# Sending wo whole behind wv, and each slice of wf behind a landed k transpose

**Trace summary.** The page is one execution under the profiler, slowest core; times in us unless marked ns, Lnnn a source line. Parts: engine busy times, 40 slices in busy tenths (PEclk is TensorE's granted clock), DMA queues, the critical chain, the costliest instruction groups (busy, mean ns, idle before and its releaser), DMA issues.

```text
span 726.6 us, 13664 instructions; the slowest of 8 cores (705.8 to 726.6 us)
## 1 busy us (share of the span) xinstructions
PE 639.6 (88%) x4626; PEld 302.9 (42%) x4626; DVE 465.8 (64%) x691; ACT 353.8 (49%) x566; POOL 63.1 (9%) x115
## 2 busy tenths in 40 slices
PE   3888372789999999999999999999999999987782
PEld 1333141344444444444444444444444444433331
DVE  4166262386777777777777777777777777773451
ACT  3237161369555555555555555555555555541120
POOL 5001020100000000000000000000000000000000
PEclk9999597799999999999999999999999999997997
DMA  8999999754777789566885669977889955554432
GB/s 171 176 188 126 161 162 109 158 112 79 161 160 160 111 153 181 128 148 148 148 129 153 156 150 160 160 160 160 124 143 158 176 130 130 115 108 98 102 72 87
DMA packets 184500, 101.90 MB, mean 140 GB/s; under 512 B 167024, under 2 KB 167280, under 8 KB 184432
## 3 DMA queue, kind: packets, MB, share of 16 engines
q1 hardware_dynamic: 165888, 42.82, 43.2%
q0 software_dynamic: 18544, 58.20, 32.7%
HBM read 53.81 MB, written 16.78 MB: 97 GB/s over the span
## 4 chain that ended last, share of the span: by engine, by line
PE 74%; DMA 13%; DVE 5%; issue 2%; ACT 2%; SPq 2%; POOL 1%; DVEq 0%; ACTq 0%; POOLq 0%
PE R L156 67%; DMA wv<-wvT 6%; DMA kT<-phi 3%; DMA lnAT<-lnA 3%; PE R L207 2%; PE R L234 2%; PE R L226 1%; PE kva L244 1%; DVE bn L430 1%; DMA lnBT<-lnB 1%; SPq L875 1%; SPq L876 1%; DMA xs<-x 1%; ACT qk L698 1%; DVE rot L493 1%
## 5 line engine op out<-in xcount | busy, mean ns | idle before, releaser
L156 PE MATMUL R<-wq,lnAT 128*128 128x512 bf16 x464 | 107.6, 386 | 13.6 <-DMA lnAT<-lnA 13.6
L156 PE MATMUL R<-wo,YT 128*128 128x512 bf16 x512 | 117.5, 383 | 2.1 <-DVE xr L547 1.1
L156 PE MATMUL R<-wf,lnBT 128*128 128x512 bf16 x448 | 105.8, 391 | 10.9 <-DMA lnBT<-lnB 6.7
L156 PE MATMUL R<-wk,lnAT 128*128 128x512 bf16 x464 | 107.2, 385 | 0.0
L156 PE MATMUL R<-wv,lnAT 128*128 128x512 bf16 x464 | 104.9, 379 | 0.0
L477 DVE TENSOR_TENSOR rot<-qk,tabS_s 128x2048 bf16<-128x2048 bf16 x32 | 39.2, 1225 | 57.1 <-ACT qk L683 56.6
L715 ACT CAST Asb<-R 128x512 bf16<-128x512 f32 x128 | 65.9, 610 | 18.8 <-PE R L207 18.8
L677 ACT CAST qk<-R 128x512 bf16<-128x512 f32 x64 | 36.8, 588 | 76.4 <-PE R L156 70.9
L156 PEld LDWEIGHTS R<-wo,YT 128*128 128x128 bf16 x512 | 48.2, 99 | 60.7 <-issue 5.2
L156 PEld LDWEIGHTS R<-wf,lnBT 128*128 128x128 bf16 x448 | 44.7, 100 | 66.7 <-issue 17.3
L156 PEld LDWEIGHTS R<-wq,lnAT 128*128 128x128 bf16 x464 | 43.7, 99 | 64.8 <-issue 16.9
(11 more groups left out here) (74 smaller groups left out, 656.8 us busy)
## 6 DMA issues: line engine op xcount, KB each, us to landing
xs<-x POOLq DMA_DIRECT2D x30, 512.0 KB, 7.8
xr<-x POOLq DMA_DIRECT2D x29, 512.0 KB, 4.7
out<-xr POOLq DMA_DIRECT2D x29, 512.0 KB, 5.6
wq<-wqT POOLq DMA_DIRECT2D x4, 512.0 KB, 16.4
wk<-wkT POOLq DMA_DIRECT2D x4, 512.0 KB, 26.4
wv<-wvT POOLq DMA_DIRECT2D x4, 512.0 KB, 36.0
wo<-woT POOLq DMA_DIRECT2D x4, 512.0 KB, 11.2
wf<-wfT POOLq DMA_DIRECT2D x4, 512.0 KB, 13.7
```

The lines of the kernel that those rows point to most:

```text
L156: m = pe.matmul(bank(b), lhs[:, k, :], w[:, k * D + half * 512:k * D + half * 512 + 512], start=(k == 0), stop=(k == 7))
```

**Timings so far.**

| what | value |
|---|---|
| time, median of 3 runs | 724.02 us (722.32 to 724.94) |
| the profiled execution's own time | 728.16 us |
| its span on the slowest core | 726.6 us |
| TensorE busy | 639.6 us (88%) |
| VectorE busy | 465.8 us (64%) |
| ScalarE busy | 353.8 us (49%) |
| DMA traffic of that core | 101.90 MB, mean 140 GB/s |
| chain that ended last | TensorE 74%, DMA 13%, VectorE 5% |

**Task.**

```python
# per sequence: x is (4096, 1024) float32; 16 heads of 64
n = layernorm(x)
q, k, v = n @ Wq.T, n @ Wk.T, n @ Wv.T
q, k = phi(rope(q)), phi(rope(k))            # phi(z) = elu(z) + 1
# causal linear attention, with K_sum and KV summed over the rows so far
KV    = KV + k_t[:, None] * v_t[None, :]
K_sum = K_sum + k_t
y_t   = (q_t @ KV) / max(q_t . K_sum, 1e-6)
x = x + y @ Wo.T
x = x + layernorm(x) @ sign(Wf).T
```

**Patch.** GpSimd's list of loads is put in another order and given other waits. All four slices of wo are issued without a wait behind the loads of x of chunks 4 and 5, which stand behind wv. The loads of x of chunk 6, of the residual rows of chunk 0 and of x of chunk 7 follow. The first three slices of wf wait for the k transposes of chunks 2, 3 and 4 to have landed, the fourth for that of chunk 5, inside the loop. The load of x of chunk 8 and of the residual rows of chunk 1 stand behind the third slice of wf. `slot(c)` is the count that a transpose's semaphore has when the transpose of chunk c has landed.

```diff
             load_x(4)
             load_x(5)
 
-            gp.wait_ge(p_v, 6)
-            load_w(wo, wo_d, "wo", 0)
+            for a in range(WS):
+                load_w(wo, wo_d, "wo", a)
             load_x(6)
-            gp.wait_ge(p_k, 8)
-            load_w(wo, wo_d, "wo", 1)
-            gp.wait_ge(p_v, 8)
-            load_w(wo, wo_d, "wo", 2)
+            load_r(0)
             load_x(7)
-            gp.wait_ge(p_q, 10)
-            load_w(wo, wo_d, "wo", 3)
-            load_r(0)
-            gp.wait_ge(p_v, 10)
-            load_w(wf, wf_d, "wf", 0)
+            for c in (2, 3, 4):
+                gp.wait_ge(d_kT[c % 2], slot(c))
+                load_w(wf, wf_d, "wf", c - 2)
             load_x(8)
-            gp.wait_ge(p_k, 10)
-            load_w(wf, wf_d, "wf", 1)
             load_r(1)
-            gp.wait_ge(p_v, 12)
-            load_w(wf, wf_d, "wf", 2)
-            gp.wait_ge(p_k, 12)
-            load_w(wf, wf_d, "wf", 3)
             for i in range(I0, N + 7):
                 if has(i + 3):
                     load_x(i + 3)
                 if i - 4 < N - 3:
                     load_r(i - 4)
+                if i == I0:
+                    gp.wait_ge(d_kT[1], slot(5))
+                    load_w(wf, wf_d, "wf", 3)
                 c = i - 7
```

**Predicted.** Where the change acts, the kernel was taken as bound by DMA transposes sharing the transfer engines with weight loads. The terms -12 - 2 + 2 + 2 gave -10 us, so 714 us, between 706 and 724 us.

**After the run.** The kernel now needs 1.0% less time.

The changed kernel takes 717.63 us (median) against 724.02 us, a ratio of 0.9895 with a 95% interval of 0.9851 to 0.994: about 1% faster. The spans of the eight cores were 705.8 to 726.6 us before and are 704.8 to 715.2 us after; their mean fell from 715.2 to 709.0 us.

A forecast was written before the change was run, and what follows sets the result against it.

The forecast's parts named there:

- 12 of the 15.11 us as saved: At TensorE's second stall, before chunk 3's kT: most of the wait goes, 12 us saved, one wf slice still sharing.
- 2 us from a TensorE clock that falls less often: In the matmuls behind the second stall: TensorE's clock falls less, so about 2 us are saved with that stall.
- I add 2 us to the first stall.: At the wait for chunk 4's normalised rows: wo's last slice and chunk 0's residual rows ahead of it cost 2 us.
- The way to a slower kernel that the forecast had named: Wo's run holds chunk 4's transpose, chunk 0's kT 10 us longer; second stall moves to chunk 4's kT; some 729 us.
- the slices of wf behind each kT meet later transposes: Behind kT, wf's slices now meet the transposes of chunks 4 and 5, at an estimated cost of 2 us.

**Why the prediction was right in direction and too large.**

The forecast was 714 us, 10 us less than before; the gain was 6.4 us, from 724.02 to 717.63 us.

**The main cause of the gain was the one named: TensorE no longer waits for the k transposes of chunks 2 and 3, 13.0 us in the mean of the cores.** Before, slices of wf and residual rows went out beside the q and k transposes of these chunks, and TensorE waited 8.6 to 21.3 us for them on every core, 15.11 us on the slowest. The change lets a slice of wf go only when a k transpose has landed, and that wait is gone: chunk 3's k transpose (kT) took 4.8 us from issue to landing instead of 22.61 us. With wf held back and wo left as it was, the kernel took 710.05 us, 0.988 of the time before (0.9815 to 0.9944), as much as the whole change gives; with wo sent early and wf left as it was it took 721.81 us, a ratio of 1.0024 (0.9987 to 1.006).

**Term by term.** The forecast took 12 of the 15.11 us as saved, because one slice of wf could still share; all of it went. It took 2 us from a TensorE clock that falls less often. This was not earned on the slowest core: the sets of sixteen projection matmuls that took longer than the 3.63 us of the full clock took 6.02, 5.92 and 5.30 us before (core 0) and 5.77, 5.30, 5.11 and 5.58 us after (core 3), 6.4 and 7.2 us too much in all. Over the eight cores these sets took 5.4 us too much in the mean before and 4.2 us after, so 1.2 us were earned there.

**The step that failed first: "I add 2 us to the first stall."** The first stall was taken to stay at the transpose of chunk 4's rows, and only wo's last slice and the residual rows were counted as new ahead of it, with room in the transfer engines for part of them. But the other three slices moved too, to right behind wv, and all four landed between 59 and 70 us. The room was narrow as well: in the kernel before the engines' busy share was 0.71 from 58 to 62 us, and in the next two stretches 1.06 and 1.54 (stretch: us, busy per engine (count), TensorE clock, DMA share, GB/s):

```profile
62.00:66.00 4.00, 3.04 (x30) 1.50 (x29) 3.69 (x4) 2.47 (x6) 0.71 (x1) 1.00 1.06 227
66.00:70.00 4.00, 3.06 (x29) 1.39 (x27) 3.44 (x6) 2.27 (x5) 0.70 (x1) 1.00 1.54 110
```

So the stall moved to chunk 0's k transpose, which had been in time before, landing 7.1 us after its issue: it now stood 22.85 us from issue to landing, and TensorE waited 12.62 us. On the slowest core that is no longer than the 13.56 us before. But the rows read for the forecast were of one core: over all eight the first stall was 7.2 us in the mean, five cores having less than 8 us, and after the change it is 13.2 us, since all eight now wait 12.3 to 14.4 us. That costs 6.0 us in the mean of cores where 2 had been added. (The way to a slower kernel that the forecast had named has this in part, chunk 0's kT held back by 10 us, which measured some 16 us; its other part, a second stall moving on to chunk 4's kT, did not come.)

Two runs show that wo, with the loads of x and residual rows behind it, is the cause: with them let go only after chunk 0's kT, this wait was gone and TensorE waited 10.3 to 13.1 us for chunk 4's rows on every core; with them only after chunk 4's rows, TensorE waited 8.4 to 11.0 us for chunk 2's kT. In all three places, transposes under the run of wo were late. What this costs depends on the place: these two kernels took 714.99 and 709.29 us, 0.9942 and 0.9871 of the time before, and in the mean of the cores their spans were 7.3 and 3.9 us above those of the kernel with wf held back alone.

**The second step that was mis-sized: the slices of wf behind each kT meet later transposes, "2 us".** On the slowest core two new waits came to 3.31 + 3.98 = 7.3 us. When chunk 4's kT has landed, the third slice of wf goes out at 118.52 us and four loads of 512 KB follow it without a wait; a transpose of Y issued at 119.23 us took 14.22 us, and the division that needs its buffer held TensorE for 3.31 us. The last slice of wf, out at 142.01 us with two loads behind it, lay beside the transpose of chunk 7's rows, 12.33 us, and TensorE waited 3.98 us. The other seven cores have 0 to 3.7 us of this; the mean of all is 2.3 us. That the burst of loads is the cause is read from the trace; no run took it away.

**The balance in the mean of cores:** 13.0 us of waits saved and 1.2 us of clock, 6.0 and 2.3 us given back, which makes 5.9 of the 6.2 us by which the mean span fell. On cores 4 to 7 alone it is 14.6 + 1.2 - 9.7 - 1.3, or 4.8 us, where the mean span fell by 4.55 us.

**How a queue of loads makes transposes late.** Free of loads, a q or k transpose landed 3.2 or 3.3 us after its issue; under the four slices of wo it took 22.85 us and came in as the last load in the queue landed. The DMA views show why (queue: packets, MB, share of 16 engines). The first two lines are the loads' queue and the transposes' queue of the kernel after in the two microseconds from 59 us, with both at work; the third is the transposes' queue of the kernel before in the one microsecond from 128 us, with no load under way.

```profile
q0 software_dynamic: 173, 0.33, 97.9%
q1 hardware_dynamic: 168, 0.04, 15.8%
...
q1 hardware_dynamic: 1141, 0.28, 128.4%
```

Beside loads, the two queues move packets nearly one for one, so the transposes get 84 packets in a microsecond instead of 1,141. The packets are of very unequal size: over the whole span those of the transposes' queue have 258 B in the mean (165,888 packets), those of the loads' queue 3,138 B (18,544). An estimate from the first two lines: 16 engines times 2 us, shared by some 170 pairs of packets, is about 0.19 us for a pair.

The Trainium skill says on its page "DMA: Bandwidth & Descriptors" (section "Queues, rings and completion order") that each engine takes its queues in turn and drains a whole packet before it switches. The trace agrees with the taking of turns, with 173 packets against 168; whether a packet of that page is one that the profile counts, no run here shows.

**What to carry to other kernels.**

Where short transposes and bulk loads share the transfer engines, release a bulk load by the landing of the transposes it would disturb, not by the progress of the arithmetic that happens to stand near it. Sending a bulk load earlier is no gain in itself: ask which transposes lie under its new place. And where the slowest of several cores is the metric, read each stall on every core, since a stall that is 13 us on one can be 1 us on another.

**What the runs showed that had not been expected.**

Transposes were held up in their issue as well as in their transfer. SyncE's issue of one transpose, 1.2 or 1.3 us when no loads are queued, took up to 11.51 us under wo in the changed kernel, and 14.53 and 14.02 us in the two runs that let wo go later; since SyncE issues in a fixed order, every transpose behind it went out late as well. In the last of these runs the transpose that TensorE waited 10.98 us for, chunk 2's kT, landed only 3.4 us after its issue: it was late because its issue was, at 91.24 us.

TensorE's clock fell in the new stall, and stayed low for some microseconds behind it. From the stretches of the kernel after (us, busy per engine (count), TensorE clock, DMA share, GB/s):

```profile
62.00:66.00 4.00, 0.00 (x0) 0.00 (x0) 2.99 (x4) 0.43 (x1) 0.00 (x0) 1.00 1.08 171
66.00:70.00 4.00, 0.00 (x0) 0.00 (x0) 0.00 (x0) 0.00 (x0) 0.00 (x0) 0.54 1.04 274
70.00:74.00 4.00, 0.00 (x0) 0.00 (x0) 0.00 (x0) 0.00 (x0) 0.00 (x0) 0.50 1.23 240
74.00:78.00 4.00, 3.40 (x22) 1.67 (x23) 0.54 (x1) 2.06 (x4) 0.00 (x0) 0.50 1.23 183
78.00:82.00 4.00, 3.34 (x11) 1.13 (x9) 2.09 (x4) 1.16 (x3) 0.00 (x0) 0.76 0.56 166
```

With TensorE idle from 62 us on, the granted clock is 0.50, the 1.2 GHz level, by 70 us, and it is still there while the first matmuls run. The sixteen at 75.57 us took 5.77 us, the sixteen at 83.61 us 3.63 us: a stall of 12.62 us cost 2.1 us more behind it.
